# A two-layer MetaFormer on one core: the approach to GpSimd's scatters, the closing of the first half's tiles, and the residual addition of every expert's second chunk

**Profile.** The page is one execution under the profiler, slowest core; times in us unless marked ns, Lnnn a source line. Parts: engine busy times, 40 slices in busy tenths (PEclk is TensorE's granted clock), DMA queues, the critical chain, the costliest instruction groups (busy, mean ns, idle before and its releaser), DMA issues.

```text
span 779.8 us, 12151 instructions
## 1 busy us (share of the span) xinstructions
PE 563.3 (72%) x2809; PEld 449.9 (58%) x2809; DVE 567.5 (73%) x1711; ACT 524.0 (67%) x931; POOL 483.2 (62%) x501
## 2 busy tenths in 40 slices
PE   0369945535469999999977988838803988888880
PEld 0257735524347777788755767726702777677760
DVE  4766448999958767777984899938730788888892
ACT  7967536746468888999974776727621877777760
POOL 5521212777777772177777776777772177777774
PEclk9999975555579999999997999877955999999995
DMA  9966899957159999999953575527835134454410
GB/s 209 199 141 168 207 257 315 326 122 249 55 183 303 367 361 358 286 316 329 314 193 88 158 263 170 173 99 228 273 106 160 35 111 131 152 151 149 140 35 13
DMA packets 123606, 153.90 MB, mean 197 GB/s; under 512 B 16356, under 2 KB 91467, under 8 KB 122400
## 3 DMA queue, kind: packets, MB, share of 16 engines
q1 hardware_dynamic: 109536, 125.44, 54.6%
q0 software_dynamic: 13824, 27.87, 11.1%
q10 hardware_dynamic: 192, 0.02, 0.0%
HBM read 80.42 MB, written 70.42 MB: 193 GB/s over the span
## 4 chain that ended last, share of the span: by engine, by line
PE 24%; POOL 24%; issue 19%; DVE 11%; SPq 8%; DMA 6%; ACT 5%; POOLq 1%; DVEq 0%; ACTq 0%
POOL rows_back L699 9%; PE banks L1609 7%; POOL l_rows_scratch L686 6%; PE banks L1611 6%; PE banks L1610 5%; PE banks L1615 5%; POOL slots_scratch L715 5%; SPq L425 4%; POOL out_x L750 3%; DMA tile_rows<-l_rows_scratch 3%; DMA slots_scratch<-rows_out,slot 2%; DMA edge_lo<-x_lo 1%; ACT x_norm L798 1%; DVE l_z_neg L1551 1%; DVE l_hidden_lo L1520 1%
## 5 line engine op out<-in xcount | busy, mean ns | idle before, releaser
L699 POOL DMA_INDIRECT rows_back<-l_y_scratch,y_rows_of_tokens x128 | 139.1, 1087 | 71.7 <-issue 43.3
L686 POOL DMA_INDIRECT l_rows_scratch<-rows,slots x128 | 129.2, 1009 | 62.1 <-issue 62.1
L750 POOL DMA_INDIRECT out_x<-l_out,rows_rest x80 | 85.7, 1072 | 28.2 <-issue 28.0
L868 ACT ACTIVATE hidden<-banks,tile_w 128x512 f32<-128x512 f32 x92 | 63.2, 688 | 20.9 <-PE banks L1611 12.6
L715 POOL DMA_INDIRECT slots_scratch<-rows_out,slot x64 | 63.6, 994 | 19.5 <-issue 18.9
L1752 PE MATMUL banks<-image_hi,conv_w_sign 128*128 128x512 f32 x144 | 68.0, 472 | 1.5 <-DVE image_lo L1410 1.5
L1752 PE MATMUL banks<-image_lo,conv_w_sign 128*128 128x512 f32 x144 | 66.4, 461 | 0.0
L1314 DVE TENSOR_TENSOR tile_x_lo<-banks,tile_x_hi 128x512 fp32r<-128x512 f32 x46 | 31.8, 691 | 44.5 <-ACT tile_x_hi L859 44.3
L1028 ACT ACTIVATE l_hidden<-banks,l_biases 128x512 f32<-128x512 f32 (+1 forms) x96 | 59.7, 622 | 5.5 <-PE banks L1611 5.0
L1520 DVE TENSOR_TENSOR l_hidden_lo<-l_hidden,l_hidden_hi 128x512 fp32r<-128x512 f32 (+1 forms) x96 | 57.5, 599 | 6.3 <-ACT l_hidden_hi L1010 6.2
L1337 DVE TENSOR_TENSOR hidden_lo<-hidden,hidden_hi 128x512 fp32r<-128x512 f32 x92 | 59.7, 690 | 0.0
(11 more groups left out here) (278 smaller groups left out, 1806.8 us busy)
## 6 DMA issues: line engine op xcount, KB each, us to landing
tile_w<-l_weights_scratch SPq DMA_DIRECT2D x46, 518.0 KB, 5.2
tile_rows<-l_rows_scratch SPq DMA_DIRECT2D x46, 272.0 KB, 5.0
l_y_scratch<-y_rows SPq DMA_DIRECT2D x46, 256.0 KB, 5.3
slots_scratch<-empty_row SPq DMA_DIRECT2D x8, 1290.0 KB, 15.5
l_weights_scratch<-l_w_split SPq DMA_DIRECT2D x16, 512.0 KB, 4.6
l_w_parts<-l_weights_scratch SPq DMA_DIRECT2D x8, 1024.0 KB, 6.6
conv_w_raw<-in_L_conv_weight SPq DMA_DIRECT2D x4, 1152.0 KB, 16.4
rows_norm<-slots_scratch SPq DMA_DIRECT2D x7, 640.0 KB, 4.5
```

The source lines that it names most:

```text
L686: nc.gpsimd.indirect_dma_start(out=xs, out_offset=bass.IndirectOffsetOnAxis(ap=pos[:, k, b, g:g + 1], axis=0), in_=rowb[:, b, g, :], in_of ...
L699: nc.gpsimd.indirect_dma_start(out=back[:, b % HALF, k, g, :], out_offset=None, in_=ys[0:(h + 1) * TH * N, :], in_offset=bass.IndirectOffs ...
L750: nc.gpsimd.indirect_dma_start(out=out_rows, out_offset=bass.IndirectOffsetOnAxis(ap=rB[q][:, k0 + t, C + 1:C + 2].bitcast(U32), axis=0), ...
L868: nc.scalar.activation(hb[:, 2 * q + f, :], ps[:, 2 * q + f, :], ACT.Gelu, bias=part(W[r][:, 2 * F0 + f:2 * F0 + f + 1])).then_inc(gelu_ok, 1)
```

**Old kernel.**

| what | us |
|---|---|
| median of 3 runs | 784.46 (783.95 to 787.5) |
| the profiled execution | 781.65, its span 779.8 |

**Task.**

```python
x = x + L0_conv(ln_c(x), ...)     # x (8, 32, 32, 128): 3x3 conv, batch norm over all rows, leaky relu
t = tokens(x)                     # 8192 tokens of 128
t = t + L0_ffn(ln_t(t), ...)      # softmax over 8 experts, top 2; each 128 -> 256, exact gelu, -> 128
x = image(t)
x = x + L1_conv(ln_c(x), sign(w)) # 3x3 conv, SAME, 128 -> 128 channels
t = tokens(x)
t = t + L1_ffn(ln_t(t), ...)      # argmax of 8 experts, capacity 1.25; 128 -> 512, relu, -> 128

# L1_ffn
kept = pos < C                    # pos: rank of the token within its expert, C = 1280
buf  = zeros(E, C, D).at[idx, where(kept, pos, C)].set(x, mode='drop')
ybuf = relu(buf @ w1 + b1) @ w2 + b2
y    = nan_to_num(ybuf[idx, min(pos, C - 1)] * (prb * kept), nan=0, posinf=1e4, neginf=-1e4)
```

**Change tried.** Approach: image 0 takes its activation, residual and transposes by halves of four blocks; its routing (exponentials, ranks, places) is finished before the residual of image 1 is added. Early closing: at tile 23 the transposes of tiles 21 and 22 and the down products of tile 22 come before tile 23's up products, and both outputs are stored at once. Unread products: TensorE takes 7, 8, 12 and 8 products of 128x128 whose results nobody reads, at the head of four stages. Experts: VectorE adds the residual of every expert's second chunk (dve_adds), GpSimd only scatters it; and the 256-column guards use tensor_scalar, as the 512-column ones do, in place of scalar_tensor_tensor with constants from a tile.

```diff
+BY_POOL = [k for k in range(TB1) if k % GR != 1]
...
+    def turns(n):
+        return isinstance(n, int) and n == TH
+
     def by_tiles(eng, tile):
         for n in range(6):
             tile(n, n // 4, n % 4)
-        with eng.Fori(1, NT0 // 4 - 2) as j:
+        with eng.Fori(1, TH // 4) as j:
+            for i in range(2, 6):
+                tile(4 * j + i, j + i // 4, i % 4)
+        for n in range(TH - 1, TH + 3):
+            tile(n, n // 4, n % 4)
+        with eng.Fori(TH // 4 + 1, NT0 // 4 - 2) as j:
             for i in range(2, 6):
                 tile(4 * j + i, j + i // 4, i % 4)
...
+    def dve_adds(turn, k):
+        return k % GR == 1 or (isinstance(turn, int) and turn == E // 2 - 1 and k >= GR)
...
+                    if s in (TH - 1, TH):
+                        store_y(s - 2)
+                    if s == TH:
+                        store_y(s - 1)
                     load_w(s + 3, experts[(s + 3) % 4])
-                if s >= 2:
+                if s >= 2 and s not in (TH - 1, TH, TH + 1):
                     store_y(s - 2)
...
-                    if not last or k < GR:
+                    if not dve_adds(E // 2 - 1 if last else j, k):
                         pool.wait_ge(z_ok, TB1 * j + k + 1)
                         if not first or k >= 2:
                             pool.wait_ge(out_ok[p], j * (16 * SENT[p]) + 16 * sent[p])
                         nc.gpsimd.tensor_tensor(zo[:, p, 0:w], z2[:, p, 0:w], rB[q][:, k0:k0 + w, 0:C],
                                                 ALU.add).then_inc(zo_ok, 1)
-                        pool.wait_ge(zo_ok, TB1 * j + k + 1)
+                        pool.wait_ge(zo_ok, 4 * j + BY_POOL.index(k) + 1)
                     else:
-                        pool.wait_ge(added_ok, k - GR + 1)
+                        pool.wait_ge(added_ok, 2 * j + 1 + (k - GR + 1 if last and k >= GR else k // GR))
...
-            relus(0, 0)
+            def chances(b):
+                act.wait_ge(rt_max, b + 1)
+                nc.scalar.activation(dx[:], dx[:], ACT.Exp).then_inc(rt_exp, 1)
+
+            for h in range(2):
+                t = slice(TPB * h, TPB * (h + 1))
+                nc.scalar.activation(rb[0][:, t], y0[:, t, 0, :], ACT.Relu, bias=bn[:, 8:9], scale=bn[:, 7:8])
+                nc.scalar.activation(ng[0][:, t], y0[:, t, 0, :], ACT.Relu, bias=bn[:, 10:11],
+                                     scale=bn[:, 9:10]).then_inc(act_ok, 1)
+            by_channels(0)
+            std(var2, 1, 1, std2)
             relus(1, 1)
-            for b in range(NB + 1):
+            norm2(0)
+            chances(0)
+            relus(2, 0)
+            for b in range(1, NB + 1):
                 if b < NB:
                     by_channels(b)
-                if b > 0:
-                    act.wait_ge(rt_max, b)
-                    nc.scalar.activation(dx[:], dx[:], ACT.Exp).then_inc(rt_exp, 1)
...
+                if turns(n):
+                    copy_y(n, r)
                 if before(n, NT0):
...
-                if since(n, 1) and before(n, NT0 + 1):
...
+                if since(n, 1) and before(n, NT0 + 1) and not turns(n):
+                    copy_y(n, r)
...
-            add_act(0)
+            for h in range(2):
+                t = slice(TPB * h, TPB * (h + 1))
+                dve.wait_ge(act_ok, h + 1)
+                cr(stt(X[:, t, 0, :], ng[0][:, t], bn[:, 12:13], X[:, t, 0, :], ALU.mult, ALU.add))
+                i = tt(X[:, t, 0, :], X[:, t, 0, :], rb[0][:, t], ALU.add)
+                i.then_inc(x1_ok if h else x1_half, 1)
             dve.wait_ge(x1_ok, 1)
             norm2_var(0)
             extras()
             for b in range(NB):
                 norm2(b)
-                if b + 1 < NB:
+                if 0 < b < NB - 1:
                     add_act(b + 1)
                 choose(b)
                 if b == 0:
                     place0(b)
+                    add_act(1)
                 if b + 1 < NB:
                     dve.wait_ge(x1_ok, b + 2)
...
+                if turns(n):
+                    weighted_y(n, m, r)
+                    weighted_y(n + 1, m + (r + 1) // 4, (r + 1) % 4)
                 if before(n, NT0 - 1):
...
+            def z2_free(turn, k):
+                back = (turn, k - 2) if k >= 2 else (turn - 1, k - 2 + TB1)
+                if not dve_adds(*back):
+                    dve.wait_ge(zo_ok, 4 * back[0] + BY_POOL.index(back[1]) + 1)
+
+            def add_rest(n, turn, k):
                 q, k0, w, p = k // GR, k % GR * TPB, WIDTH[k % GR] // P, k % 2
                 dve.wait_ge(z_ok, n + 1)
-                dve.wait_ge(out_ok[p], (E // 2 - 1) * (16 * SENT[p]) + 16 * sum(WIDTH[m % GR] // P for m in range(p, k, 2)))
+                if since(turn, 1) or k >= 2:
+                    dve.wait_ge(out_ok[p], turn * (16 * SENT[p]) + 16 * sum(WIDTH[m % GR] // P for m in range(p, k, 2)))
                 tt(zo[:, p, 0:w], z2[:, p, 0:w], rB[q][:, k0:k0 + w, 0:C], ALU.add).then_inc(added_ok, 1)
...
-                elif step == 1 and w < TPB:
-                    dve.wait_ge(z1_ok, n + 1)
-                    stt(z4[:, 0:w], a, 0.0, bound(0, w), ALU.is_lt, ALU.mult)
-                    stt(z3[:, 0:w], a, 0.0, bound(2, w), ALU.mult, ALU.is_equal)
-                    if not first:
-                        z2_free(n)
-                    stt(z2[:, p, 0:w], a, 0.0, bound(1, w), ALU.is_gt, ALU.mult).then_inc(zs_ok, 1)
                 elif step == 1:
                     dve.wait_ge(z1_ok, n + 1)
                     ts(z4[:, 0:w], a, 0.0, -BIG, ALU.is_lt, ALU.mult)
                     ts(z3[:, 0:w], a, 0.0, 0.0, ALU.mult, ALU.is_equal)
                     if not first:
-                        z2_free(n)
+                        z2_free(turn, k)
...
+                        turn, kk = j if k >= back else j - 1, (k - back) % TB1
+                        guard(step, TB1 * j + k - back, turn, kk, first and k - back < 2)
+                        if step == 3 and dve_adds(turn, kk):
+                            add_rest(TB1 * j + k - back, turn, kk)
...
+            def busy(bank, n):
+                for _ in range(n):
+                    mm(ps[:, bank, 0:P], mean_of[:], ident[:], start=True, stop=True)
...
                 for h in range(2):
+                    if b == 0:
+                        pe.wait_ge(x1_ok if h else x1_half, 1)
                     transposes(4 + h, lambda t: X[:, TPB * h + t, b, :], TPB, tr2_ok)
 
             def gate0(b):
-                pe.wait_ge(xc2_ok, 2 * b + 2)
                 for t in range(NG):
+                    if t % TPB == 0:
+                        pe.wait_ge(xc2_ok, 2 * b + t // TPB + 1)
...
+            busy(0, 7)
             turn_x1(0)
             gate0(0)
+            ranks0(0)
             for b in range(1, NB):
                 turn_x1(b)
-                ranks0(b - 1)
+                if b > 1:
+                    ranks0(b - 1)
                 gate0(b)
...
                 if before(n, NT0):
                     pe.wait_ge(cL_ok, n + 1)
...
+                if turns(n):
                     turn_x(m + (r + 1) // 4, (r + 1) % 4)
-                if since(n, 1) and before(n, NT0 + 1):
-                    if since(n, 3):
-                        pe.wait_ge(yb_ok, n - 2)
-                    for f in range(FC0):
-                        pe.wait_ge(lo_ok, 2 * n + f - 1)
-                        u, h = W[(r + 3) % 4], 2 * (1 - q) + f
-                        a, b = U1 + C * f, U1 + F0 + C * f
-                        product(ps[:, 5 - q, :], u[:, a:a + C], u[:, b:b + C], hH[:, h, :], hL[:, h, :],
-                                f == 0, f == FC0 - 1).then_inc(down_ok, 1)
-                if since(n, 2):
-                    pe.wait_ge(yb_ok, n - 1)
-                    if since(n, 3):
-                        pe.wait_ge(yz_ok, n - 2)
-                    transposes(7, lambda t: yb[:, q, P * t:P * (t + 1)], TPB, yt_ok)
+                    turn_y(n, q)
+                    down(n, r)
+                    turn_y(n + 1, 1 - q)
+                    up(n, m, r)
+                else:
+                    if before(n, NT0):
+                        up(n, m, r)
+                    if before(n, NT0 - 1):
+                        turn_x(m + (r + 1) // 4, (r + 1) % 4)
+                    if since(n, 1) and before(n, NT0 + 1):
+                        down(n, r)
+                    if since(n, 2) and not (isinstance(n, int) and turns(n - 1)):
+                        turn_y(n, q)
 
             pe.wait_ge(sel0_ok, NB)
...
```

More of the change, by code:

```diff
@@ L124, in build @@
     alp = sb("alpha", [P, 1])
-    eps = sb("eps", [P, 6])
+    eps = sb("eps", [P, 3])
     nought = sb("nought", [P, 1])
@@ L293, in build @@
     bn_mv, bn_sum, bn_var, bn_std, bn_ok = sems("bn_mv", "bn_sum", "bn_var", "bn_std", "bn_ok")
-    act_ok, neg_ok, x1_ok = sems("act_ok", "x_neg_added", "x1_ok")
+    act_ok, x1_ok = sems("act_ok", "x1_ok")
     var2, std2, shift2, tr2_ok, xc2_ok, gate_ok = sems(
@@ L326, in build @@
```

(87 more changed lines are left out.)

15 lines of the change are left out of this document (2 added, 13 removed).

**After the run.** Change in run time: -1.1%.

| | before | after |
|---|---|---|
| median, us (20 runs each) | 785.88 | 776.63 |
| ratio, 95% interval | | 0.9888 (0.987 to 0.9905) |
| the profiled execution, its span | 781.65, 779.8 | 776.61, 774.8 |
| granted TensorE clock, mean | 0.854 | 0.875 |

The change takes 9.2 us off; 13.5 us were forecast (771 us, with 763 to 778 as the range). The forecast time was reckoned from 784.5 us, the median of three runs, and the kernel before stands at 785.88 us in twenty; so of the 5.6 us by which the time missed, 4.3 us are gain that did not come. The two profiled executions lie only 5.0 us apart, because the one before was an early one: its first scatter came at 130.50 us, and in three more kernels that share its first part it came at 132.49 to 133.47 us.

The account below looks back on a forecast made before the run. It took GpSimd's scatter and gather chain, then VectorE stalled behind GpSimd's addition in the expert stage, as bounds. Middle 5, experts 6, unread products 1.5 and smaller gains 1 made 13.5 us off 784.5: 771 us, between 763 and 778.

Parts of the forecast that it names:

- The expert stage: Expert stage: moving GpSimd's 512-column addition to VectorE was to save 0.9 us from each of seven experts, 6 us.
- What paces the experts: Expert stage: VectorE loses 1.2 us of stall and gains 0.7 us of work; nearly full GpSimd is relieved of 1.2 us.
- The unread products ahead of the experts: Head of the expert stage: unread products on TensorE replace cold ones, 1.5 us.
- The earlier first scatter: Layer 0, first stage: GpSimd's first scatter comes 4 us earlier, of which the tiles gain about 2 us.
- The early closing: Tile 23: closing the first half's tiles early takes about 3.9 us off GpSimd's 28.34 us wait; TensorE bubble 2 us.
- The cap: Middle: second half's y rows, there at about 405 us where GpSimd arrives at 410, limit the 6 us to near 5.
- the middle: GpSimd's wait for the first half's y rows, then gathers and scatters until 592 us: 6 us gain, capped near 5.
- The smaller gains: No place named: 1 us added to the sum for smaller gains.
- the warm start: Head of the expert stage: unread products replace cold ones, 1.5 us.
- the addition on VectorE would wait for its output buffer: Expert stage: wait for the buffer's scatters, added 0.7 us a chunk and closing bubble outweigh gains, 790 us; slower 0.02.

**Why the prediction was right in direction and range, and 4 us too hopeful.**

The main cause: VectorE is no longer held by GpSimd's 512-column addition of each expert's second chunk. The expert part of the change put alone into the kernel before brought 776.42 us against 785.36 (0.9825 to 0.9921 of it), and cut the stage from the last slot scatter to the last output scatter from 180.05 to 173.3 us; everything else in the change, put in alone, brought 2.1 us. Beside that addition l_z_neg, the guard's first comparison of 256 columns, took 1.84 us; clear of it 0.41 us. The expert part also changes the form of the 256-column guards; the form alone cut the stage by 1.1 us (to 178.9 us), so some 5.6 of the 6.7 us are the addition's. The addition was not moved by itself in any run.

- **The expert stage: right, with some luck in the terms.** The forecast was 0.9 us an expert, 6 us in all: a stall of 1.2 us taken away, an addition of 0.7 us taken on and 0.2 us back from the form, which is 0.7 us, rounded up to 0.9 with GpSimd's relief beside it. The period of an expert fell from 19.8 to 19.0 us in the regular part, and the stage lost 6.7 us by its own part: 5.5 us over the first six steps from expert to expert, and 1.6 us in the seventh (16.56 to 14.98 us), where VectorE made the second chunk's addition already before and takes no new work on; the stage's two ends differ by 0.4 us the other way. The stall was larger than forecast, 1.4 us (l_z_neg 1.8 us in the regular part, 0.41 us undisturbed), and a smaller one replaced it: GpSimd's 256-column addition now meets l_hidden_lo, which takes 1.15 instead of 0.69 us, while the addition itself went from 734 to 1014 ns on average. 1.4 and the 0.36 us of the shorter guard forms, less 0.69 and 0.46, is 0.6 us, and 0.8 us was measured; the 0.2 us between stay open.
- **What paces the experts: VectorE, not GpSimd's load.** The prediction counted both. In the kernel before GpSimd waited 7.3 us in 100 us for chunks (640 to 740 us), so it had slack; with its first addition of each expert cut to 128 columns from the third expert on, 0.7 us less, and its second addition kept, the kernel took 785.81 us against 785.37. There the hold stayed as large, 1.43 us, but moved from l_z_neg to l_hidden_lo, on which TensorE waits, so the run shows that GpSimd's relief alone gains nothing, but not with the hold in its old place. Nor was it the form of the guard: with tensor_scalar alone l_z_neg still took 1512 ns and the time was 783.79 against 785.36 us.
- **The unread products ahead of the experts: right, somewhat small.** 1.5 us were forecast; the stage is shorter by 1.9 us with them in the kernel without the expert part (178.2 against 180.05), and by 2.0 us in the kernel with it (171.3 against 173.3). In the kernel before the first products of 512 columns there took 0.63 us each at a granted clock of 0.50 (600 to 602 us), in the kernel after 0.40 us at 1.00 (603 to 605 us), behind 3.7 us of unread products. No run left these out by themselves, and the unread products at the other three stage heads were not measured apart.

```profile
599.91 0.63 PE L1610 MATMUL banks<-slots_lo,l_w_parts 128*128 128x512 f32 x1
```

```profile
597.50 3.72 PE L1658 MATMUL banks<-ident,mean_of_channels 128*128 128x128 f32 x16 [23.48 <-DMA slots_scratch<-rows_out,slot]
...
603.48 0.40 PE L1647 MATMUL banks<-slots_lo,l_w_parts 128*128 128x512 f32 x1
```

- **The earlier first scatter: right, and not passed on.** 4 us were forecast for GpSimd's first scatter of layer 0; counted from the last constant of the batch norm it came 3.5 us earlier (15.9 instead of 19.4 us after it). But the tiles, forecast 2 us earlier, began 0.5 us later by the same count. VectorE's way from the first scatter to the first tile grew from 89.4 to 93.4 us, the same in each of the kernels on either side. Two things make that up. The second image's square root now finds its table unloaded after a wait of ScalarE, which holds VectorE for 1.77 instead of 0.37 us: with a small square root ahead of that wait, which loads the table early, the way was 91.9 us. The other 2.5 us are as long as the residual of image 1, which was put off and not taken away; no run shows that by itself. This is one step of the sum that failed: a gain of GpSimd's chain was taken as a gain of VectorE's, of which the prediction had itself said that it was busy for 78 of 85 us.
- **The early closing: mis-sized, and the main miss.** From a first half's outputs stored one tile early the forecast was a bubble of 2 us on TensorE and a gain of 6 us, capped at 5 us. The bubble is 6.1 us (tiles 23 to 25 took 13.7 us against 7.6 before): there VectorE waits 1.98 us for ScalarE and TensorE 2.06 us for VectorE, while the kernel before keeps TensorE busy from 316 to 332 us without a gap, and TensorE's granted clock was 0.50 for the products behind it, 0.63 us each in place of 0.39. So the second half's y rows came later, and what GpSimd had won at the first gather (3.7 us against the whole change without the closing) went into a pause of 6.26 us between the halves. The cap was seen, but reckoned with the end of the tiles of before: there the last y rows landed at 410.5 us and GpSimd came to their first gather at 416.2 us (the forecast had 405 and 410 us), a room of 5.8 us, and the bubble used it up. Without the closing the ratio was 0.9914 (0.9884 to 0.9944), with it 0.9888 (0.987 to 0.9905), so a small gain of the closing is not excluded; but the approach, the closing and the unread products together brought 2.1 us (0.2 to 3.8), which leaves no room for 5 us in the middle.
- **The smaller gains, 1 us, of which the forecast named none: not found.** The kernel with the approach, the closing and the unread products gained 2.1 us in all, 1.9 of them in the expert stage.

The sum as measured: 6.7 for the experts, 2.0 for the warm start, about 0 to 1 for the approach and the closing together, against 9.2 us. Of the forecast 13.5 us the 5 us of the middle and the 1 us are what is missing. That the addition on VectorE would wait for its output buffer, the way to a slower kernel, did not happen: it waited 0.7 us in the whole stage. The time still fell inside the range of 763 to 778 us, 5.6 us above its centre: the range had room for the middle to fail nearly whole, and the experts and the warm start came out a little above their terms.

What the Trainium skill says in "SBUF — State Buffer", section "Who interferes with whom", bears on the main cause: VectorE and GpSimd share one pair of SBUF ports, held for a whole instruction, and a VectorE instruction with two SBUF inputs or in a two-port mode contends with a GpSimd instruction that reads SBUF. The trace agrees in what is held: with two inputs from SBUF the l_z_neg of before (1.84 us beside the addition) and l_hidden_lo (2.12 us), and l_z_neg as tensor_scalar (1512 ns), whose undisturbed 0.42 us for 512 columns, against 0.68 us of a tensor_tensor, fit a two-port mode. It agrees in what is not held: l_z, which takes one input from PSUM, took its usual 0.69 us inside a GpSimd addition of 1.26 us. The Trainium skill also says there that the second to start is the one that waits; in the rows of this case VectorE's record starts 0.3 us before GpSimd's and still ends after it, and in the milder meeting both instructions are long (1.15 and 1.13 us, against 0.69 and 0.71 us). There the measurement decides.

**What to carry to other kernels.**

When an instruction of VectorE takes several times what its sister of the same shape takes, look at what GpSimd does in the same moment; then ask which engine paces the stage before choosing who gives way: moving a 1.2 us addition onto the busier engine paid, because it removed 1.4 us of hold for 0.7 us of work, while relieving GpSimd by 0.7 us alone paid nothing and only moved the hold to another instruction. A chain that starts earlier is worth only what the engines beside it can follow, so follow every engine from the changed point to the next meeting, and reckon a cap with the change's own side effects. Bringing one result of a pipeline forward empties the pipeline: count the distance between the tiles on both sides of it, here 6 us for one closing.

**What the runs showed of the hardware that was not expected.**

- The hold follows the moment, not one instruction. With GpSimd's timing shifted by 0.7 us an expert, the same 1.21 us addition lengthened l_hidden_lo from 0.69 to 2.12 us and left l_z_neg at 0.41 us.
- The hold is 1.4 us for an addition of 1.21 us, longer than the addition. Beside l_z, which takes one input from PSUM, an addition of 1.26 us left both at their usual length.
- A table load of 1.28 us is placed right ahead of the function that needs it, and does not wait with it: in the kernel before the square root's load ran at 127.27 us, right behind the exponentials, and only the root itself waited 3.32 us for VectorE. Behind functions that need no table of their own, such as a relu or a copy, it slides behind their waits as well: here it came 7.3 us after the exponentials that made it needed, on VectorE's path. "ScalarE: Activation LUTs" of the Trainium skill, section "Table sets: the hidden batching unit", says that relu and copy are in every set; the trace agrees, as both relus run behind the exponentials with no load between.
